# A four-network graph kernel: sums that are copied into the matmul banks first, deeper buffers, and loads and splits moved into neighbouring blocks

## The chip, the core and the metric

The kernel runs on one core of a Trainium2 chip. A core has five engines with a queue each: TensorE (PE; its weight loads are listed as PEld), VectorE (DVE), ScalarE (ACT), GpSimd (POOL) and SyncE (SP, which here only issues DMAs). GpSimd also issues the indirect DMAs (gathers and scatters). All of them meet in an on-chip memory of 128 partitions; TensorE writes into eight banks of its own, which VectorE and ScalarE read and write. Sixteen DMA engines move data to and from the main memory. The metric is the time of one execution on the device, in microseconds (us).

## What is computed

A graph has 18870 nodes with 256 features each, in float32, and 9435 edges sorted by destination. Four small graph networks run one after the other, each with a residual add. The reference, cut down:

```python
h = maximum(layernorm(x), 0);  x = x + L0(h)      # 4 conv layers, then x @ post_w + post_b
h = maximum(layernorm(x), 0);  x = x + L1(h)      # pruned weights; msg = w * (h @ W.T)[src]; segment_sum by dst
h = maximum(layernorm(x), 0);  x = x + L2(h)      # 2 relational layers over 10 basis matrices, below
h = maximum(layernorm(x), 0);  x = x + L3(h)      # below

def rgcn_layer(h, basis, comp, loop_w, bias):     # network 2, twice
    msg = sum_b comp[etype, b] * (h[src] @ basis[b]) * enorm
    return segment_sum(msg, dst) + bias + h @ loop_w
# L2: e = relu(layer1(h)); e = relu(layer2(e)); return layernorm(e + h) * ln_g + ln_b

# L3: m = relu(h[src] + h[dst] + edge_attr)
#     s = segment_sum(m, src) + segment_sum(m, dst) + (1 + eps) * h
#     s = relu(batchnorm(s @ W1)); return relu(batchnorm(s @ W2))
```

The four are called network 0 to network 3 here, as in the code (L0 to L3); network 2 is thus the third one.

## The kernel before, in words

Nodes are taken in 37 steps (`NODE_STEPS`) of `KT` = 4 tiles of 128 nodes, edges in 37 steps (`EDGE_STEPS`) of `KC` = 2 chunks of 128 edges; there are `NC` = 74 chunks. The program is a row of some thirty blocks. In a block every engine has its own list of instructions, tied together by semaphores; between blocks there is a barrier for all engines. `walk` and `run_steps` write a block's software pipeline: each engine gets pairs of (lag, function), and in step t the function with lag k works on step t-k. `first(s, ring)` guards the waits for a buffer that comes free.

What matters here, in order of time in the profile:

- `load_all` (L685) is a block that only loads; `split_in_two` (L1002, L1004) is a block in which VectorE rounds a float32 matrix to a high part and forms the low part, since the basis products run as three products of rounded parts.
- `carry_over` is the block that mends sums of nodes whose edges lie in two chunks: it reads the last row of each chunk (L652), subtracts the bias (L659), turns it through TensorE (L666), copies it (L661), and GpSimd adds it to the table with an indirect DMA that accumulates (L671). It runs five times, with the tags l1, l2c1, l2c2, l3c and l3sc.
- `nodes_l0`: the node pass after network 0. Ahead of it stand a block that loads the biases, one that makes index maps, and one that loads its weight.
- `l1_edges` computes network 1's messages, and `sum_edges` (tag l1s) sums them: ScalarE weighs a matrix (L1383), TensorE multiplies (L1394), VectorE adds the bias into `res` (L1405), SyncE stores; `seg`, `res`, banks and semaphores are in rings of two.
- `l2_edges`, for each of two layers, loads and splits the basis (2.9 MB with the loop weight for layer 1), then runs its edge loop, then `carry_over`.
- `nodes_l2` is the node pass of network 2. It starts with two loads of single key fields (L1718) that only network 3 needs. For a step GpSimd gathers, for each node, the sums of network 1 and of both layers of network 2 (L1739, 3 x 256 numbers) and adds the first to x (`join`, L1748); VectorE and ScalarE normalize; TensorE transposes (`turn`, L1044), multiplies by W1 and adds the second sum, transposed, by matmuls with the identity (`hide`, L1770, L1772); ScalarE keeps the result (L1795, L1801); TensorE adds the third sum by a matmul of the identity with it and multiplies by W2 (`project`, L1783, L1785). A 128-column float32 matmul runs as two passes. VectorE forms V (`mix`, L1829) and its statistics, ScalarE normalizes (L468), VectorE multiplies by g and adds x (`add`, L1837, L1840); GpSimd adds the bias b (L1752).
- `l3_edges` has two passes over the edges, by destination and by source, with its carry blocks.
- `nodes_l3` loads and splits its weights W2 and W1 in blocks of their own. Its first pass makes H = relu(norm(x)) * (1+eps) + sums: SyncE loads x (`ne_X`, L2120) and dense sums (`ne_S`, L2121), GpSimd gathers (`ne_Gd`, L1030), VectorE takes statistics (L447) and makes H (`make`, L2147, L2152), TensorE turns H and forms its Gram matrix (L2169, L1044). All are in rings of two, and the load of step s waits for the make of step s-2. A short block on the Gram matrix follows (gram block below), then the two dense layers and the last loop (tag ng).

## Time and profile before

| | us |
|---|---|
| median of 3 executions | 4591.83 (4588.98 to 4594.52) |
| profiled execution, its own time | 4591.46 |
| its span | 4589.8 |
| end of network 0's layers; first load of `nodes_l0`'s block | 912.8; 923.4 |
| `sum_edges` of network 1 | 1386.4 to 1449.3 |
| its carry block; load; split; layer 1's edges | to 1464.0; 1475.4; 1485.4; 2114.7 |
| carry block; load; split; layer 2's edges | to 2129.6; 2140.2; 2149.1; 2713.0 |
| carry block; load of `nodes_l2`; `nodes_l2` | to 2727.5; 2733.4; 3223.8 |
| `l3_edges` with both carry blocks | to 3671.8 |
| load W2, split; load, split W1 | to 3676.5, 3678.8; 3684.4, 3686.7 |
| first pass of `nodes_l3`; gram block | to 4012.5; 4023.8 |
| two dense layers; scale; last loop | to 4449.1; 4452.7; 4589.6 |

Each time is the point in the trace at which SyncE leaves a block. TensorE is busy 3590.0 us (78% of the span), VectorE 2785.4, GpSimd 1991.9, ScalarE 1672.0. These are sums over stages with different limits, and a block has to be read by its own windows, waits and timelines. In these a row begins with its start in the span and its duration, then engine, line, operation, and what it writes and reads; in square brackets stands how long the engine had been idle and what ended that. SPq and POOLq are the engines' queues. TensorE's rows group passes: x8 are eight.

### The profile page before, as it was taken

The page shows a single profiled execution, that of the slowest core. Times are in us where ns is not written, and L with a number is a line of the kernel's source. Part 1 is how long each engine was busy: PE and PEld are TensorE (multiplying, and loading weights), DVE is VectorE, ACT ScalarE, POOL GpSimd, SP SyncE. Part 2 cuts the span into 40 slices and gives each one's busy share as a digit, 9 for nine tenths or more (in the row PEclk, how much of TensorE's full clock was granted, in tenths as well). Part 3 has the DMA queues.
Part 4 walks back from the last instruction along what each step waited for, and adds up shares of the span by engine and source line. Part 5 has one row for each costly group of instructions (what it writes and reads, how often), then busy time and mean ns, then how long its engine had stood idle before and what let it go on. Part 6 is the DMA issues. An engine that isn't in the chain of part 4 may idle for free. (4 is left out here: it accounts for less than half of the span.)

```text
span 4589.8 us, 64176 instructions
## 1 busy us (share of the span) xinstructions
PE 3590.0 (78%) x17336; PEld 2832.9 (62%) x17336; DVE 2785.4 (61%) x7597; ACT 1672.0 (36%) x3980; POOL 1991.9 (43%) x1837
## 2 busy tenths in 40 slices
PE   4959988878883899995999958999223547699985
PEld 3846666567752788884888846777111345578864
DVE  6767766577763676764666635887454345555553
ACT  1526433367772221210101104555342033355553
POOL 0523644477560555542444427774675534300000
PEclk6969999977797999997999979999555677899995
DMA  2824544466533222212111127664454666500019
GB/s 77 289 51 129 141 127 128 125 181 185 146 87 115 58 68 65 66 59 63 33 37 37 37 53 233 221 225 133 151 165 154 219 174 180 163 0 0 0 51 286
DMA packets 425784, 541.07 MB, mean 118 GB/s; under 512 B 72747, under 2 KB 367606, under 8 KB 425468
## 3 DMA queue, kind: packets, MB, share of 16 engines
q1 hardware_dynamic: 346077, 323.32, 21.9%
q0 software_dynamic: 79520, 215.56, 17.5%
q8 instruction: 80, 1.31, 0.1%
q14 instruction: 107, 0.88, 0.1%
HBM read 322.97 MB, written 215.73 MB: 117 GB/s over the span
## 5 line engine op out<-in xcount | busy, mean ns | idle before, releaser
L1648 DVE SCALAR_TENSOR_TENSOR l2e_M<-psum,coef,l2e_M 128x256 f32<-128x256 f32 x1332 | 581.1, 479 | 286.4 <-PE psum L1550 261.3
L1550 PE MATMUL psum<-l2e_Bhigh,l2e_gThigh 128*128 128x512 f32 x1480 | 581.3, 393 | 8.5 <-DVE l2e_M L1648 8.5
L1550 PE MATMUL psum<-l2e_Blow,l2e_gThigh 128*128 128x512 f32 x1480 | 578.1, 391 | 0.0
L1550 PE MATMUL psum<-l2e_Bhigh,l2e_gTlow 128*128 128x512 f32 x1480 | 577.5, 390 | 0.0
L1582 ACT ACTIVATE l2e_gThigh<-psum 128x512 fp32r<-128x512 f32 x74 | 44.2, 598 | 895.5 <-PE psum L1526 895.5
L1506 POOL TENSOR_TENSOR l2e_Mlow<-l2e_M,l2e_Mhigh 128x512 fp32r<-128x512 f32 x74 | 95.5, 1290 | 536.7 <-ACT l2e_Mhigh L1599 536.7
L967 PE MATMUL psum<-l_W,l_aggT 128*128 128x256 f32 x1184 | 324.6, 397 | 0.0
L1550 PEld LDWEIGHTS psum<-l2e_Bhigh,l2e_gThigh 128*128 128x128 f32 x1480 | 278.9, 188 | 67.1 <-DVE l2e_M L1648 11.1
L1550 PEld LDWEIGHTS psum<-l2e_Bhigh,l2e_gTlow 128*128 128x128 f32 x1480 | 278.5, 188 | 58.5
L1550 PEld LDWEIGHTS psum<-l2e_Blow,l2e_gThigh 128*128 128x128 f32 x1480 | 278.8, 188 | 55.7
L834 POOL DMA_INDIRECT l_G<-sums,sorted_rec x222 | 231.5, 1043 | 150.5 <-PE psum L954 103.3
L2169 PE MATMUL psum<-ne_H 128*128 128x257 f32 x592 | 184.4, 479 | 131.3 <-DVE ne_H L2152 130.4
L2169 PEld LDWEIGHTS psum<-ne_H 128*128 128x128 f32 x592 | 141.9, 246 | 168.3 <-DVE ne_H L2152 99.4
L1975 PE MATMUL psum<-l_M,l_seg 128*128 128x256 f32 x148 | 76.3, 672 | 216.0 <-ACT l_seg L1957 216.0
L967 PEld LDWEIGHTS psum<-l_W,l_aggT 128*128 128x128 f32 x1184 | 204.3, 193 | 34.4 <-issue 0.4
L447 DVE BATCH_NORM_STATS2 l_n_st<-l_G 128x6 f32<-128x256 f32 x370 | 135.6, 416 | 145.6 <-DMA l_G<-x,sorted_rec 131.4
L1030 POOL DMA_INDIRECT ne_Gd<-sums,slot_of x148 | 139.9, 946 | 192.1 <-DVE ne_H L2152 136.2
L1052 PE MATMUL psum<-na_W,na_yT 128*128 128x256 f32 x592 | 183.5, 478 | 37.9 <-ACT na_yT L1153 37.9
L1975 PEld LDWEIGHTS psum<-l_M,l_seg 128*128 128x128 f32 x148 | 43.5, 324 | 248.2 <-ACT l_seg L1957 135.8
L1877 POOL DMA_INDIRECT l_G<-x,sorted_rec x148 | 149.8, 1012 | 80.7 <-issue 44.8
L1478 POOL DMA_INDIRECT l2e_G<-node_sums,map x148 | 141.8, 958 | 98.5 <-POOLq L998 54.7
L1052 PEld LDWEIGHTS psum<-na_W,na_yT 128*128 128x128 f32 x592 | 142.0, 246 | 67.4 <-ACT na_yT L1153 28.0
(448 smaller groups left out, 9286.0 us busy)
## 6 DMA issues: line engine op xcount, KB each, us to landing
sums<-R SPq DMA_DIRECT2D x148, 256.0 KB
node_sums<-zero SPq DMA_DIRECT2D x1, 18944.0 KB
dense_sums<-zero SPq DMA_DIRECT2D x1, 18944.0 KB
na_X<-in_x SPq DMA_DIRECT2D x37, 512.0 KB, 5.2
x<-na_X SPq DMA_DIRECT2D x37, 512.0 KB, 3.6
node_sums<-l2e_res SPq DMA_DIRECT2D x74, 256.0 KB, 2.1
nd_X<-x SPq DMA_DIRECT2D x37, 512.0 KB, 3.6
x<-nd_X SPq DMA_DIRECT2D x37, 512.0 KB, 3.3
```

Of the source, the lines that this page charges most:

```text
L447: nc.vector.bn_stats(self.st[:, par, k, :], tile[:, k, :]).then_inc(self.sampled, 1)
L834: nc.gpsimd.indirect_dma_start(out=G[:, g % 4, j, :], out_offset=None, in_=tables[i - 1] if i else A["x"], in_offset=bass.IndirectOffsetOn ...
L967: nc.tensor.matmul(out, aggT[:, g % 2, 2 * j + h, :], W[:, i % 2, h, :], start=h == 0, stop=False)
L1030: nc.gpsimd.indirect_dma_start(out=G[:, r, j, :], out_offset=None, in_=table, in_offset=bass.IndirectOffsetOnAxis(ap=slot_of[:, s * KT + j ...
L1052: ins = nc.tensor.matmul(C.bank[banks + k // 2][:, (k % 2) * D:(k % 2 + 1) * D], xT[:, h, k * P:(k + 1) * P], W[:, h, :], start=h == 0, st ...
L1478: nc.gpsimd.indirect_dma_start(out=G[:, par, j, :], out_offset=None, in_=flat, in_offset=bass.IndirectOffsetOnAxis(ap=C.map3[layer - 1][:, ...
L1506: nc.gpsimd.tensor_tensor(Mp[1][:, par, :, :], M[:, par, :, :], Mp[0][:, par, :, :], ALU.subtract).then_inc(mlow, 1)
L1550: ins = nc.tensor.matmul(C.bank[1 + (i + 2 * par) % 4][:, :], gT[x][:, par, 2 * j + h, :], B[y][:, h, 2 * p:2 * p + 2, :].rearrange("p b d ...
L1648: ins = nc.vector.scalar_tensor_tensor(out=out, in0=bank, scalar=c, in1=out, op0=ALU.mult, op1=ALU.add)
L1877: nc.gpsimd.indirect_dma_start(out=G[:, r, f * KC + j, :], out_offset=None, in_=x3, in_offset=edge_index(C, s * KC + j, field)).then_inc(g ...
L1975: ins = nc.tensor.matmul(C.bank[par][:, j * D:(j + 1) * D], seg[:, par, j, :], M[:, r, j, :], start=True, stop=True)
L2169: nc.tensor.matmul(C.bank[h][:, 0:D + 1], H[:, r, k, h * P:(h + 1) * P], H[:, r, k, :], start=first(s, 1) and k == 0, stop=last_step(s, n) ...
```

## The change

Names and lines of the new kernel differ from those above by some tens of lines; the functions keep their names.

- `nodes_l2`: the bank pairs 4 to 7 are written once by TensorE at the start (16 matmuls, `opened`). In each step ScalarE copies the third gathered sum into the banks (`seed`), and the products with W2 add to it; the matmuls with the identity in `project` are gone. In `hide` the second sum is transposed into the banks first, in transpose mode, and the products with W1 add to it. `project` waits for `seeded` in place of `valued`. The weights and biases are loaded behind the second load of x, in the same block. The two loads of keys are gone.
- `l3_edges` loads whole records of 32 bytes for the keys (two loads, each chunk a row of 4 KB), takes the key field with two copies and turns it with two transposes.
- `carry_over` reads the head row of each chunk too, VectorE adds it, and the indirect DMA writes without accumulating. It can also carry a list of splits: ScalarE makes the high parts and VectorE the low ones, and SyncE issues a late load.
- Network 2's basis: one half is loaded at the start of `l1_edges` (for layer 1) or of layer 1's edge loop (for layer 2), the other in the carry block, and both are split there. The blocks of their own are gone.
- `nodes_l0`: its weights are loaded behind its first load of x and the biases at its end; the index maps are made by VectorE at the end of network 0.
- `sum_edges`: rings of four.
- `nodes_l3`: x and gathered sums in rings of four, `S` in a ring of two with its load two steps later than that of x, `make` two steps and `copy` three steps after the load. The load of W2 and both splits move into the gram block, on ScalarE and GpSimd.

```diff
 def carry_over(...)
-        tail = m.sb(f"{tag}_tail", [P, D])
-        more = m.sb(f"{tag}_more", [P, D])
+        tail, head, more = (m.sb(f"{tag}_{x}", [P, D]) for x in ("tail", "head", "more"))
...
+                sp.dma_start(head[0:NC, :], ends[0]).then_inc(read, 16)
                 sp.dma_start(table[ZROW:ZROW + 1, :], bias[0:1, :]).then_inc(zero, 16)
+                if late:
+                    late(sp)
...
-                nc.vector.tensor_copy(more[0:NC, :], C.bank[0][0:NC, 0:D]).then_inc(copied, 1)
+                nc.vector.tensor_tensor(more[0:NC, :], C.bank[0][0:NC, 0:D], head[0:NC, :], ALU.add).then_inc(copied, 1)
+                for i, (whole, high, low) in enumerate(split):
+                    dve.wait_ge(rounded, i + 1)
+                    nc.vector.tensor_tensor(low, whole, high, ALU.subtract).then_inc(cut, 1)
+
+            @block.scalar
+            def _(act):
+                for (whole, high, low), here in zip(split, raw):
+                    act.wait_ge(*here)
+                    nc.scalar.activation(high, whole, ACT.Copy).then_inc(rounded, 1)
...
-                                             in_=more[0:NC, :], in_offset=None, compute_op=ALU.add).then_inc(added, 16)
+                                             in_=more[0:NC, :], in_offset=None).then_inc(put, 16)
...
 def sum_edges(...)
-        seg = m.sb(f"{tag}_seg", [P, 2, KC, P])
-        res = m.sb(f"{tag}_res", [P, 2, KC, D])
+        seg = m.sb(f"{tag}_seg", [P, 4, KC, P])
+        res = m.sb(f"{tag}_res", [P, 4, KC, D])
...
 def nodes_l2(...)
-                for keys, row in ((C.skey, 0), (C.nkey, 1)):
-                    sp.dma_start(keys[:, :], rec_s[row:EP + row, R_SRC].rearrange("(c p) -> p c", p=P),
-                                 allow_slow_non_contiguous=True).then_inc(C.keyed, 16)
...
+                    if s == 1:
+                        for tile, name in ((b, "l2_b"), (g, "l2_g")):
+                            sp.dma_start(tile[:, :], A[name].broadcast_to([P, D])).then_inc(ready, 16)
+                        for tile, name in ((W1, "l2_lw1"), (W2, "l2_lw2")):
+                            sp.dma_start(tile[:, :, :], A[name].rearrange("(h p) d -> p h d", p=P)).then_inc(ready, 16)
...
+                for bank in range(4, 8):
+                    for k in range(4):
+                        ins = nc.tensor.matmul(C.bank[bank][:, k * P:(k + 1) * P], C.ident[:, :], C.ident[:, :], start=k == 0, stop=k == 3)
+                    ins.then_inc(opened, 1)
...
                     for q in range(2):
+                        for k in range(KT):
+                            nc.tensor.matmul(C.bank[2 + q][:, k * P:(k + 1) * P], G[:, s % RG, k, 1, q * P:(q + 1) * P], C.ident[:, :],
+                                             is_transpose=True, start=k == 0, stop=False)
                         for h in range(2):
-                            nc.tensor.matmul(C.bank[2 + q][:, :], W1[:, h, q * P:(q + 1) * P], eT[:, s % 2, h, :], start=h == 0, stop=False)
-                        for k in range(KT):
-                            ins = nc.tensor.matmul(C.bank[2 + q][:, k * P:(k + 1) * P], G[:, s % RG, k, 1, q * P:(q + 1) * P], C.ident[:, :],
-                                                   start=False, stop=k == KT - 1)
+                            ins = nc.tensor.matmul(C.bank[2 + q][:, :], W1[:, h, q * P:(q + 1) * P], eT[:, s % 2, h, :], start=False, stop=h == 1)
...
-                    if s >= 2:
-                        pe.wait_ge(valued, s - 1)
+                    pe.wait_ge(seeded, s + 1)
...
-                        nc.tensor.matmul(out, C.ident[:, :], G[:, s % RG, k, 2, :], start=True, stop=False)
...
+                def seed(s, r):
+                    if s >= 2:
+                        act.wait_ge(valued, s - 1)
+                    else:
+                        act.wait_ge(opened, 4)
+                    act.wait_ge(got[s % RG], arrived(s, RG, KT))
+                    nc.scalar.activation(C.banks(4 + 2 * (s % 2), 2, KT), G[:, s % RG, :, 2, :], ACT.Copy).then_inc(seeded, 1)
...
-                         (5, lambda s, r: n2.root(nc, act, s, s % 2))])
+                         (5, lambda s, r: n2.root(nc, act, s, s % 2)), (3, seed)])
...
 def nodes_l3(...)
-            X3, S = mt.sb("ne_X3", [P, 2, KT, D]), mt.sb("ne_S", [P, 2, KT, D])
-            Gd = mt.sb("ne_Gd", [P, 2, KT, D])
+            X3, S = mt.sb("ne_X3", [P, 4, KT, D]), mt.sb("ne_S", [P, 2, KT, D])
+            Gd = mt.sb("ne_Gd", [P, 4, KT, D])
...
-                    run_steps(sp, n, [(0, load)])
+                    run_steps(sp, n, [(2, load_sums), (0, load)], 4)
...
-                    run_steps(dve, n, [(1, lambda s, r: norm.finish(nc, dve, s, r)), (0, stats), (1, make)])
+                    run_steps(dve, n, [(1, lambda s, r: norm.finish(nc, dve, s, r % 2)), (2, make), (0, stats)], 4)
...
+                        nc.gpsimd.tensor_tensor(Wp[1][:, :, :], W[:, :, :], Wp[0][:, :, :], ALU.subtract).then_inc(cut, 1)
...
+            def carry_and_split(tag, layer, loop):
+                with ExitStack() as half:
+                    raw[1:] = [Mem(nc, half).sb(f"l2_raw1_{layer}", [P, 10, D])]
+                    carry_over(nc, C, tag, 0, sums[:, layer - 1, :], biases[:, layer - 1, :], flat, C.fix3[layer - 1],
+                               loop + [(raw[h][:, :, :], B[0][:, h, :, :], B[1][:, h, :, :]) for h in range(2)],
+                               [(rawL_in, 16)][:len(loop)] + [(raw_in[h], 16 * layer) for h in range(2)], lambda sp: basis_rows(sp, layer, 1))
+            carry_and_split("l1", 1, [(rawL[:, :, :], L[0][:, :, :], L[1][:, :, :])])
+            l2_edges(nc, C, A, 1, XS, sums, biases[:, 1, :], B, L, attr_d, lambda sp: basis_rows(sp, 2, 0))
```

On TensorE, one step and a half in the middle of `nodes_l2`, before (L1785 and L1783 are `project`, L1770 and L1772 `hide`, L1044 `turn`):

```order
L1783 MATMUL psum<-nd_G,ident 128x256
L1785 MATMUL psum<-nd_W,nd_hT 128x256 x2
L1783 MATMUL psum<-nd_G,ident 128x256
L1785 MATMUL psum<-nd_W,nd_hT 128x256 x2
L1783 MATMUL psum<-nd_G,ident 128x256
L1785 MATMUL psum<-nd_W,nd_hT 128x256 x2
L1770 MATMUL psum<-nd_eT,nd_W 128x512 x2
L1772 MATMUL psum<-ident,nd_G 128x128 x4
L1770 MATMUL psum<-nd_eT,nd_W 128x512 x2
L1772 MATMUL psum<-ident,nd_G 128x128 x4
L1044 MATMUL psum<-ident,nd_E 128x128 x8
```

and now (L1826 `project`, L1813 and L1816 `hide`, L1069 `turn`):

```order
L1816 MATMUL psum<-nd_eT,nd_W 128x512 x2
L1069 MATMUL psum<-ident,nd_E 128x128 x8
L1826 MATMUL psum<-nd_W,nd_hT 128x256 x8
L1813 MATMUL psum<-ident,nd_G 128x128 x4
L1816 MATMUL psum<-nd_eT,nd_W 128x512 x2
L1813 MATMUL psum<-ident,nd_G 128x128 x4
L1816 MATMUL psum<-nd_eT,nd_W 128x512 x2
```

The matmuls with the gathered sum as the moving operand are gone from `project`, and in `hide` those with the identity stand ahead of the products.

On ScalarE, one step of `nodes_l2`, before (L455 roots, L1795 keeps the hidden product, L1801 the transpose, L468 normalizes):

```order
L455 ACTIVATE nd_n_sd<-nd_n_mv,eps 128x4 x2
L1795 ACTIVATE nd_hT<-psum 128x1024
L1801 ACTIVATE nd_eT<-psum 128x1024
L468 ACTIVATE nd_X<-nd_V,nd_n_bias,nd_n_scale 128x256 x4
L468 ACTIVATE nd_E<-nd_X,nd_n_bias,nd_n_scale 128x256 x4
L455 ACTIVATE nd_n_sd<-nd_n_mv,eps 128x4 x2
```

and now:

```order
L456 ACTIVATE nd_n_sd<-nd_n_mv,eps 128x4 x2
L1861 ACTIVATE psum<-nd_G 128x1024
L1836 ACTIVATE nd_hT<-psum 128x1024
L1842 ACTIVATE nd_eT<-psum 128x1024
L469 ACTIVATE nd_X<-nd_V,nd_n_bias,nd_n_scale 128x256 x4
L469 ACTIVATE nd_E<-nd_X,nd_n_bias,nd_n_scale 128x256 x4
L456 ACTIVATE nd_n_sd<-nd_n_mv,eps 128x4 x2
```

The copy into the banks (L1861) stands behind the roots and ahead of the two copies out of the banks.

On SyncE, from the carry block behind network 1 to the start of layer 1's edge loop, before (L118 and the branches are block ends with their barriers):

```order
L652 DMA l_tail<-node_sums 74x256
L653 DMA node_sums<-layer_bias 1x256
L649 UNCONDITIONAL_BRANCH
L118 ISA x3
L682 UNCONDITIONAL_BRANCH
L685 DMA l2e_raw<-in_l_basis 128x10x256 x2
L685 DMA l2e_rawL<-in_l_lw 128x2x256
L681 UNCONDITIONAL_BRANCH
L118 ISA x2
L1663 UNCONDITIONAL_BRANCH
```

and now:

```order
L655 DMA l_tail<-node_sums 74x256
L656 DMA l_head<-node_sums 74x256
L657 DMA node_sums<-layer_bias 1x256
L2530 DMA l_raw_1<-in_l_basis 128x10x256
L652 UNCONDITIONAL_BRANCH
L118 ISA
L1696 UNCONDITIONAL_BRANCH
L2530 DMA l_raw<-in_l_basis 128x10x256
```

The second half of the basis stands in the carry block, and the block with loads (L682 to L685) and its barriers are gone; the load at the end is the first half for layer 2.

## Rows read from the trace of the kernel before

**Rows 1.** Windows: stretch, its us, engines' busy us (x), PEclk, DMA share, GB/s
```profile
1386.00:1449.00 63.00, 39.53 (x148) 26.54 (x148) 25.58 (x37) 25.52 (x74) 0.00 (x0) 0.96 0.45 154
2850.00:3100.00 250.00, 244.66 (x1192) 186.13 (x1191) 203.51 (x492) 133.28 (x256) 179.61 (x129) 1.00 0.68 223
3240.00:3520.00 280.00, 76.32 (x148) 43.48 (x148) 140.60 (x461) 118.53 (x288) 211.22 (x210) 0.50 0.53 163
3687.00:4012.00 325.00, 216.75 (x888) 176.51 (x888) 166.23 (x445) 122.71 (x222) 139.94 (x148) 0.80 0.65 179
4453.00:4590.00 137.00, 71.39 (x296) 57.35 (x296) 45.30 (x37) 55.79 (x74) 0.00 (x0) 0.51 0.91 283
```

**Rows 2.** Timeline before the first node pass: start us, us, engine line op
```profile
913.03 0.36 SPq L685 DMA_DIRECT2D layer_bias<-in_l_b  x1
...
923.47 2.46 SPq L1084 DMA_DIRECT2D na_X<-in_x  x4
```

**Rows 3.** Timeline behind network 1: load and split of the basis
```profile
1464.28 1.07 SPq L685 DMA_DIRECT2D l2e_raw<-in_l_basis  x2
...
1475.54 1.49 DVE L1002 CAST l2e_Bhigh<-l2e_raw 128x2560 fp32r<-128x2560 f32 x1 [20.10 <-PEq L681]
1477.07 2.83 DVE L1004 TENSOR_TENSOR l2e_Blow<-l2e_raw,l2e_Bhigh 128x2560 fp32r<-128x2560 f32 x1
...
1486.19 0.98 POOL L1478 DMA_INDIRECT l2e_G<-node_sums,map  x1 [28.12 <-POOLq L998]
```

**Rows 4.** Timeline of one step of the node pass of network 2
```profile
2903.88 2.34 POOL L1748 TENSOR_TENSOR nd_X<-nd_X,nd_G 128x1024 f32<-128x1024 f32 x1 [2.26 <-DVE nd_X L1840]
...
2905.38 0.86 PEld L1772 LDWEIGHTS psum<-ident,nd_G 128*128 128x128 f32 x7 [0.24 <-issue]
...
2910.01 1.02 ACT L1801 ACTIVATE nd_eT<-psum 128x1024 f32<-128x1024 f32 x1
...
2911.35 0.41 PEld L1783 LDWEIGHTS psum<-nd_G,ident 128*128 128x128 f32 x2
...
2913.01 1.23 DVE L1837 TENSOR_TENSOR nd_X<-nd_X,nd_g 128x1024 f32<-128x1024 f32 x1 [1.97 <-ACT nd_X L468]
...
2915.66 2.34 POOL L1748 TENSOR_TENSOR nd_X<-nd_X,nd_G 128x1024 f32<-128x1024 f32 x1 [2.27 <-DVE nd_X L1840]
```

**Rows 5.** Timeline ahead of the node pass of network 3, SyncE's queue
```profile
3672.14 7.19 SPq L685 DMA_DIRECT2D ne_W<-in_l_w  x2
...
3686.75 0.38 SPq L2120 DMA_DIRECT2D ne_X<-x  x1
```

**Rows 6.** DMA issues at 901.70 and 1455.74: the last number is us to landing
```profile
sums<-l_fix,fix_row POOLq DMA_INDIRECT x1, 4.6
...
node_sums<-l_more,fix POOLq DMA_INDIRECT x1, 7.8
```

**Rows 7.** Waits from 1390 to 1440: us in total, times, longest us
```profile
DVE l1s_res L1405 <- DMA node_sums<-l1s_res: 25.8, 30, 1.6
```

**Rows 8.** Timeline of the start of the node pass of network 2
```profile
2733.96 6.78 SPq L1718 DMA_DIRECT2D nkey<-rec_s  x1
...
2758.67 2.33 POOL L1748 TENSOR_TENSOR nd_X<-nd_X,nd_G 128x1024 f32<-128x1024 f32 x1 [14.71 <-DMA nd_X<-x]
```

**Rows 9.** Timeline in the first node pass: a gather behind an add
```profile
936.27 1.23 DVE L1112 TENSOR_TENSOR na_Y<-na_Y,na_G 128x1024 f32<-128x1024 f32 x1 [3.35 <-DMA na_G<-sums,slot_of]
936.34 1.99 POOL L1030 DMA_INDIRECT na_G<-sums,slot_of  x1 [0.16 <-issue]
```

**Rows 10.** Waits from 3720 to 3980, node pass of network 3
```profile
DVE ne_n_st L447 <- DMA ne_X<-x: 115.2, 30, 4.4
```

**Rows 11.** Timeline of one step of the node pass of network 3
```profile
3853.52 1.28 DVE L2147 SCALAR_TENSOR_TENSOR ne_S<-ne_X,ne_eps,ne_S 128x1024 f32<-128x1024 f32 x1
...
3856.42 0.94 POOL L1030 DMA_INDIRECT ne_Gd<-sums,slot_of  x1 [3.93 <-DVE ne_H L2152]
...
3857.67 0.95 POOL L1030 DMA_INDIRECT ne_Gd<-sums,slot_of  x1 [0.31 <-issue]
```

235 lines of the change are left out of this document (139 added, 96 removed).

## The prediction, made before the changed kernel was run

> **What bounds the kernel now.** The page puts TensorE at 78% of the span, but that is a mean over some thirty blocks that run one after the other, so each block is read by itself. The table of windows shows the kinds. In the node pass of network 2 TensorE is full (244.66 of 250 us, granted clock 1.00). In the first node pass of network 3 no engine and no queue is (216.75 of 325 us on TensorE, DMA share 0.65). In the block that sums network 1's edges TensorE works 39.53 of 63 us. In the last loop the DMA engines are full (0.91 at 283 GB/s) [rows 1]. Between these lie short blocks in which most engines are idle. The chain of waits names only the last loop, so I use the waits and timelines of the blocks that are changed.
>
> **Loads and splits that had blocks of their own.** After network 0, loads and maps with their barriers stand from 913.03 to the next pass's first load at 923.47 [rows 2]. The maps go into the wait at network 0's end and the loads behind other work: -10.5. The loads and splits of the basis run from 1464.28 to the first gather at 1486.19 [rows 3]; the carry block ahead of them began at 1449.3. Now one half is loaded a stage ahead and the other while the carry works. ScalarE rounds 2560 elements in an estimated 2.65 us each half (a 1024-element copy takes 1.02 [rows 4]), VectorE 2.83 for the low part [rows 3]. Loading 1.3 MB should take half of the 11 us that 2.88 MB took (1464.28 to 1475.54), then 2.65, 2.83 and a barrier: 13.4 us where 36.1 stood, -22.7. For layer 2, 34.4 becomes 13.4: -21. The early halves (2.9 MB in all) may hold up first gathers by 0 to 8 us: +4. The load before the node pass of network 2, 2727.5 to 2733.4: -5.9. The load and the splits of network 3's weights, 7.0 and 2.3 us of the time from the load at 3672.14 to the first load of the pass at 3686.75 [rows 5], move beside an 11.3 us block of small chained steps on other engines: -9.3; if that cover is short, 1 or 2 of it come back.
>
> **Carry blocks.** Five of them end with an indirect write. The adding one takes 7.8 us from issue to landing, a plain one of the same shape at the end of network 0 takes 4.6 [rows 6]. The 3.2 us are saved, less 0.3 for a second small read: -2.9 each. Two are in the 13.4 above, three count: -8.7.
>
> **Summing network 1's edges.** VectorE waits 25.8 us, 30 times, for the store that frees its buffer [rows 7]; 37 steps take 62.9 us, 1.70 each. With four buffers the store's 2 us are hidden; TensorE's 39.53 us of 63 [rows 1] are 1.07 a step. I take 1.27 a step: -16 (10 to 20).
>
> **The node pass of network 2, start.** Two loads of single keys stand in SyncE's queue ahead of the first node loads, and GpSimd's first add waits 14.71 us for these [rows 8]. Keys leave: the first add comes 10.6 us after the block's start, not 25.2: -14.6. The later pass gets whole records and about 2.4 us more before its first step, beside gathers that it waits for anyway: 0.
>
> **The same pass, steady state.** Adds of one step and the next start at 2903.88 and 2915.66: 11.78 us. TensorE has no gap but 0.48. In each half of `hide` eight passes against the identity take 0.86 (seven in the row, one ahead of it). In `project` a group of six equal passes (2911.35, the next at 2912.64) takes 1.29, its two against the identity 0.43 [rows 4]. As transposes of one pass the first halve: 2 x 0.43 = -0.86. The others, 4 x 0.43, go: -1.72. TensorE then needs 11.3 - 2.6 = 8.7. ScalarE gets one copy of 1024 elements into the banks (1.02 by L1801 [rows 4]), 6.3 (133.28 / 21.2) to 7.3, and has slack. **What is late next** is a ring over two engines: GpSimd's add of 2.34, then VectorE's statistics, mix, second statistics, multiply (1.23) and add, for which GpSimd's next add waits 2.27 [rows 4]. Without VectorE's wait of 1.97 for ScalarE in it, that ring takes 11.78 - 1.97 = 9.8 us. GpSimd's own work is 179.61 us in 21.2 steps, 8.5, and 1.0 of issue gaps [rows 1]: 9.5. A thing holds it up, though: a gather issued at 936.34, just behind a VectorE add of two buffers at 936.27, took 1.99 instead of 0.95 [rows 9]. In the ring's new phase multiply and add fall on the third and fourth gather, so I add one hold of 0.8: **10.6 us** (bounds 9.8 and 11.9). That gives 1.17 x 30 = -35 and, with some 11 us in the last steps, which now wait for TensorE, and the 14.6 of its start, it makes -60 for the pass (-26 to -84). The Trainium skill ("SBUF — State Buffer", "Who interferes with whom") infers that such an add takes only the read side of the port shared with GpSimd while a gather's descriptors need the write side. By that rule there is no hold, the ring runs at 9.8 and the time is 29 us lower; the row of 1.99 us speaks against it.
>
> **The node pass of network 3.** One period is a round trip: VectorE's make ends, SyncE issues the load of x, the statistics wait up to 4.4 us for it, 30 times [rows 10], and GpSimd waits 3.93 for the same make [rows 11]. That is 325.8 us in all, 8.55 a step. With four buffers of x and of gathered sums the trip spreads over four steps. Next come GpSimd, four gathers 1.25 apart (3856.42, 3857.67) = 5.0; VectorE, 166.23 us in 38 steps, 4.4, and some 0.9 of waits for ScalarE's root = 5.3; TensorE, 216.75 us / 38 steps at a clock of 0.80, 4.6 at full; and DMA, where a step's 1.57 MB (three tiles of 0.52) at the last loop's 283 GB/s are 5.55 (179 GB/s x 8.55 us is 1.53 MB) [rows 1, 11]. Four limits so near to each other don't all run at their bounds: **5.9** (5.3 to 6.8). The first make comes 5.6 earlier too: 325.8 becomes about 231, -95 (-60 to -117).
>
> **The sum.** 10.5 - 4 + 16 + 22.7 + 21 + 8.7 + 5.9 + 9.3 + 60 + 95 = 245. The profiled execution took 4591.46 us, 0.4 under the median of 4591.83, and both round to 4346 after it.
>
> **Rivals.**
> A. *The node pass of network 2 keeps its period*, since VectorE's two adds hold all of GpSimd's gathers: 1.97 is given back as 4 x 0.5. For it: [rows 9] and that the ring, unlike now, would have no gap between add and gathers. Against it: a hold shifts the gathers into the gap. Price +35 to +45: 4381 to 4391.
> B. *The pass of network 3 gains less*: GpSimd's gathers wait behind VectorE's two adds of every step (two holds of 0.8 on 5.0: 6.6 to 6.8) or full DMA queues stretch each load. +33: 4379. Here belongs that the change doesn't do what it says: the dense sums keep two buffers, so their load still waits for the make two steps back. That trip, 0.9 + 4 + 2.5 over two steps, is 3.7 a step and binds only if a load took twice as long.
> C. *All at the bounds*: 9.8 and 5.3. 4346 - 29 - 22 = 4295.
> D. *Slower*: TensorE's clock. It is full in the pass of network 2 while TensorE is busy without a break, 0.80 in the pass of network 3 where it is busy two thirds, and 0.50 in the edges of network 3 where it works 76 of 280 us [rows 1]. The change gives the first pass breaks and makes more of it transposes. At half clock its 8.7 become 17.4, +6.8 x 37 = +250, and the 4.6 of the pass of network 3 become 9.2, 3.3 over the 5.9 forecast, +120: 4716. It decides for slower when both passes fall under a granted clock of about 0.57; at 0.80 the first runs at 10.9, a mere +11: 4357. The Trainium skill ("TensorE: Matmul & The Clock Gate", "Part 4: PE-mode transpose") says that transposes don't count as work for the clock in the same way. By that rule the pass falls to 0.8, with the 10.9 and 4357 above; against it, 8 of the passes of each step are transposes of E0 already, at 1.00.
>
> **How the numbers follow.** Forecast with its small terms' errors (4315 to 4370) 0.60; A 0.14; B 0.12; C 0.08; D 0.03 as slower, and 0.03 for mixes that end near the old time (clock and holds in both passes). A and B together give 4420. Range 4292 to 4422, with a tenth beyond on the high side and a few hundredths below. A measurement of this kernel can tell 0.2%, 9 us, from no change: faster 0.95, same 0.02, slower 0.03.
>
> **What the new profile would show.** Starts of L1748's successor 10.6 apart, first gather of a step near 0.95 and one near 1.8 (held), VectorE waiting for no level of ScalarE; TensorE 8.7 of 10.6 busy at 1.00. In the pass of network 3, steps of 5.9 at a DMA share of 0.9 and none of the 4.4 us waits. The carry blocks with splits 13.4 us, the plain ones 11.8. The sum is wrong if a clock under 0.9 shows in the pass of network 2, if gathers there all take over 1.3, or if the DMA share of the pass of network 3 stays under 0.8 with VectorE and GpSimd waiting for loads.

## The result and the profile after

| | us |
|---|---|
| before, median of 4 executions | 4593.18 (4588.98 to 4595.95) |
| changed, median of 4 executions | 4396.19 (4392.19 to 4399.72) |
| ratio | 0.9572, 95% interval 0.9555 to 0.9588 |
| span of the profiled execution, before and changed | 4589.8 and 4394.4 |

The change makes the kernel 4.3% faster. The forecast was 4346 in a range of 4292 to 4422: the sign is right, the time lies in the range, and 50 us of the 245 forecast did not come. The time is above the 4315 to 4370 which the forecast itself, without its rivals, stood for. Where the 50 us are is read best from the times at which SyncE leaves the blocks (us that each part took):

| part | before | changed | gain | forecast |
|---|---|---|---|---|
| bias, map and weight blocks ahead of `nodes_l0` | 10.5 | none | 10.5 | 10.5 |
| `nodes_l0` | 338.9 | 332.4 | 6.5 | 0 |
| `sum_edges` of network 1 | 62.9 | 39.4 | 23.5 | 16 |
| carry, load, split for layer 1 | 36.1 | 17.1 | 19.0 | 22.7 |
| carry, load, split for layer 2 | 34.5 | 16.7 | 17.8 | 21 |
| `l1_edges` and both `l2_edges` loops | 1303.4 | 1308.9 | -5.5 | -4 |
| plain carry blocks, three | 43.7 | 39.8 | 3.8 | 8.7 |
| load ahead of `nodes_l2` | 5.9 | none | 5.9 | 5.9 |
| `nodes_l2` | 490.4 | 447.0 | 43.5 | 60 |
| `l3_edges`, first pass | 300.2 | 314.8 | -14.6 | 0 |
| loads and splits ahead of `nodes_l3` | 14.9 | 5.8 | 9.1 | 9.3 |
| `nodes_l3`, first pass | 325.8 | 265.5 | 60.2 | 95 |
| `nodes_l3`, two dense layers | 425.3 | 413.5 | 11.8 | 0 |

The rest (network 0, second pass of `l3_edges`, gram block, last loop) adds some 4 us. Three parts gave less than forecast by 35, 16 and 15 us and the carry blocks by 12; `sum_edges` gave 7.5 more, and two parts of which nothing was expected gave 18.

Two of the parts move by themselves. In the runs below whose code for it is that of the changed kernel, `nodes_l0` took 331.9 to 338.8 us and the first pass of `nodes_l3` 254.3 to 267.5; the changed kernel profiled once more gave 332.4 and 263.5.

The windows of the changed kernel (stretch, its us, busy us of PE, PEld, DVE, ACT, POOL with counts, granted clock, DMA share, GB/s) are, in the order `sum_edges`, `nodes_l2`, first pass of `l3_edges`, first pass of `nodes_l3`:

```profile
1368.00:1407.00 39.00, 35.16 (x148) 30.10 (x148) 25.58 (x37) 25.32 (x74) 0.00 (x0) 0.91 0.73 249
2760.00:3020.00 260.00, 219.90 (x931) 150.68 (x930) 255.00 (x535) 170.73 (x302) 206.32 (x141) 0.95 0.74 237
3125.00:3410.00 285.00, 76.33 (x148) 43.51 (x148) 144.07 (x480) 122.12 (x296) 209.20 (x206) 0.50 0.51 158
3563.00:3828.00 265.00, 190.76 (x888) 158.78 (x888) 169.53 (x448) 117.78 (x222) 149.84 (x148) 0.87 0.84 220
```

They answer to [rows 1]. `sum_edges` is now TensorE's. In `nodes_l2` TensorE has fallen from full to 219.90 of 260 us, and VectorE is the full one, 255.00 of 260. In the pass of `nodes_l3` the DMA share rose from 0.65 to 0.84, at only 220 GB/s.

**`nodes_l2`.** One pair of steps in the timeline of the changed kernel (start, us, engine, line and operation; brackets: idle before it, and what ended that):

```profile
2905.49 1.19 DVE L1887 TENSOR_TENSOR nd_X<-nd_X,nd_g 128x1024 f32<-128x1024 f32 x1
...
2908.12 2.35 POOL L1783 TENSOR_TENSOR nd_X<-nd_X,nd_G 128x1024 f32<-128x1024 f32 x1 [2.39 <-DVE nd_X L1890]
...
2908.36 2.13 DVE L463 SCALAR_TENSOR_TENSOR nd_n_bias<-nd_n_mv,nd_n_scale 128x4 f32<-128x4 f32 x1
2910.43 2.35 POOL L1789 TENSOR_TENSOR nd_X<-nd_X,nd_b 128x1024 f32<-128x1024 f32 x1
...
2915.20 1.19 DVE L1887 TENSOR_TENSOR nd_X<-nd_X,nd_g 128x1024 f32<-128x1024 f32 x1
...
2915.45 1.77 POOL L1774 DMA_INDIRECT nd_G<-node_sums,slot_of  x1 [0.31 <-issue]
...
2917.52 0.95 POOL L1774 DMA_INDIRECT nd_G<-node_sums,slot_of  x1 [0.30 <-issue]
...
2917.77 0.16 DVE L463 SCALAR_TENSOR_TENSOR nd_n_bias<-nd_n_mv,nd_n_scale 128x4 f32<-128x4 f32 x1
...
2918.05 5.12 DVE L463 SCALAR_TENSOR_TENSOR nd_n_bias<-nd_n_mv,nd_n_scale 128x4 f32<-128x4 f32 x1
...
2918.49 2.36 POOL L1783 TENSOR_TENSOR nd_X<-nd_X,nd_G 128x1024 f32<-128x1024 f32 x1
2920.80 2.34 POOL L1789 TENSOR_TENSOR nd_X<-nd_X,nd_b 128x1024 f32<-128x1024 f32 x1
...
2923.20 2.08 ACT L469 ACTIVATE nd_X<-nd_V,nd_n_bias,nd_n_scale 128x256 f32<-128x256 f32 x4 [3.87 <-DVE nd_n_bias L463]
```

L1783 is the first add of GpSimd (L1748 in [rows 4]), L1789 its second, L463 the small VectorE instruction that makes the bias of the normalization, 128x4 from two inputs in the on-chip memory. With no add beside it, it takes 0.16 (2917.77). Here it takes 2.13 in one step, until the first GpSimd add ends. In the next it takes 5.12: it begins 0.44 ahead of the first add, while GpSimd issues a gather, and ends with the second. So VectorE looks busy while it waits, and ScalarE's normalization waits 3.87 for it. The first adds start 10.37 and 11.92 apart in turn, 11.14 in the mean, against 11.78 before and 10.6 forecast. The hold that was forecast is there too: the third gather (2915.45) takes 1.77 behind the VectorE multiplication at 2915.20.

The kernel before has the same held instruction, 0.24 behind the add at 2903.88 of [rows 4]:

```profile
2904.12 2.12 DVE L462 SCALAR_TENSOR_TENSOR nd_n_bias<-nd_n_mv,nd_n_scale 128x4 f32<-128x4 f32 x1
```

The start of the pass: the first add begins 14.3 us after the block, not 10.6, since the gathers land 8.7 us after issue beside the early loads.

**`nodes_l3`, first pass.** DMA issues of the changed kernel from 3600 to 3800, the last number is the median us from issue to landing, and the waits there:

```profile
ne_S<-dense_sums SPq DMA_DIRECT2D x30, 512.0 KB, 7.4
ne_X<-x SPq DMA_DIRECT2D x30, 512.0 KB, 11.0
ne_Gd<-sums,slot_of POOLq DMA_INDIRECT x121, 7.1
```

```profile
POOL ne_Gd L1055 <- DVE ne_H L2212: 43.9, 14, 7.5
DVE ne_n_st L448 <- DMA ne_X<-x: 34.0, 14, 4.5
```

[rows 10] had 30 waits of up to 4.4 us for x; now there are 14, up to 4.5. A load of x lands 11.0 us after its issue, where it took 3.7 before. Four or five steps of 5.0 to 5.4 us follow each other, and then three or four of 6 to 12: four buffers run full, then dry. The mean is 6.7 us, forecast 5.9.

**`l3_edges`, first pass.** The start in the changed kernel:

```profile
3099.74 0.26 SPq L2041 DMA_DIRECT2D l_recs_here<-rec_s  x1
3100.05 0.32 SPq L2041 DMA_DIRECT2D l_recs_following<-rec_s  x1
...
3118.91 0.95 POOL L1930 DMA_INDIRECT l_G<-x,sorted_rec  x1 [0.30 <-issue]
3119.12 0.27 DVE L1952 CAST l_key_lines<-l_recs_here 74x128 f32<-74x128 int32 x1 [23.05 <-DMA l_recs_following<-rec_s]
...
3133.78 0.99 POOL L1936 DMA_INDIRECT by_src<-l_M,sorted_rec  x1 [13.93 <-ACT l_M L2009]
```

The two loads of whole records are issued by 3100.4; the keys are there at 3119.1, 19 us later. GpSimd has issued its sixteen gathers of four steps by 3119.9 and then waits 13.93 for the first messages, where it waited 0.90 before the change. That is 13 of the 14.6 us lost.

**The carry block behind network 1**, changed kernel:

```profile
1407.72 0.28 SPq L655 DMA_DIRECT2D l_tail<-node_sums  x1
...
1413.85 0.42 DVE L665 TENSOR_TENSOR l_tail<-l_tail,layer_bias 74x256 f32<-74x256 f32 x1 [9.05 <-DMA l_head<-node_sums]
...
1416.22 4.27 POOL L686 DMA_INDIRECT node_sums<-l_more,fix  x1 [66.97 <-DVE l_more L667]
1416.44 2.81 DVE L670 TENSOR_TENSOR l_Blow<-l_raw,l_Bhigh 128x2560 fp32r<-128x2560 f32 x1
1417.33 2.34 ACT L676 ACTIVATE l_Bhigh<-l_raw 128x2560 fp32r<-128x2560 f32 x1 [6.94 <-DMA l_raw<-in_l_basis]
```

The write that no longer accumulates takes 4.27 us to issue: it begins 0.2 us ahead of a VectorE subtraction of 2560 elements with two inputs, and ends 1.2 us after it. In the last carry block, which splits nothing, the same write takes 1.34. The tail and the head arrive 6.1 us after the first issue, where the tail alone needed 3.9.

### The profile page after: what moved, and what is told of

Its sections match the earlier page's. It is cut to its first block and busy times, and to the rows that moved or that the text cites. A ratio compares the mean times of both kernels' runs of the same rounds, so it can differ in the third digit from the quotient of the medians.

```text
span 4394.4 us, 62809 instructions
## 1 busy us (share of the span) xinstructions
PE 3464.5 (79%) x16778; PEld 2734.9 (62%) x16778; DVE 2821.2 (64%) x7590; ACT 1716.7 (39%) x4024; POOL 2021.1 (46%) x1839
## 5 line engine op out<-in xcount | busy, mean ns | idle before, releaser
L1583 PE MATMUL psum<-l_Bhigh,l2e_gThigh 128*128 128x512 f32 x1480 | 582.6, 394 | 8.3 <-DVE l2e_M L1681 8.3
L1583 PE MATMUL psum<-l_Blow,l2e_gThigh 128*128 128x512 f32 x1480 | 578.6, 391 | 0.0
L1583 PE MATMUL psum<-l_Bhigh,l2e_gTlow 128*128 128x512 f32 x1480 | 578.0, 391 | 0.0
L1583 PEld LDWEIGHTS psum<-l_Bhigh,l2e_gThigh 128*128 128x128 f32 x1480 | 279.5, 189 | 66.7 <-DVE l2e_M L1681 10.8
L1583 PEld LDWEIGHTS psum<-l_Bhigh,l2e_gTlow 128*128 128x128 f32 x1480 | 279.0, 189 | 59.0
L1583 PEld LDWEIGHTS psum<-l_Blow,l2e_gThigh 128*128 128x128 f32 x1480 | 279.4, 189 | 55.5
L2229 PE MATMUL psum<-ne_H 128*128 128x257 f32 x592 | 159.1, 428 | 85.1 <-DVE ne_H L2212 85.0
L2229 PEld LDWEIGHTS psum<-ne_H 128*128 128x128 f32 x592 | 124.2, 215 | 113.8 <-DVE ne_H L2212 64.4
L2034 PEld LDWEIGHTS psum<-l_M,l_seg 128*128 128x128 f32 x148 | 43.5, 324 | 241.9 <-ACT l_seg L2013 128.5
L1826 PE MATMUL psum<-nd_W,nd_hT 128*128 128x256 f32 x592 | 153.4, 417 | 38.6 <-ACT nd_hT L1836 38.6
L456 ACT ACTIVATE l_n_sd<-l_n_mv,eps 128x2 f32<-128x2 f32 (+1 forms) x222 | 64.6, 291 | 296.2 <-DVE l_n_mv L451 296.2
```

What stands on the lines that cost most here:

```text
L1583: ins = nc.tensor.matmul(C.bank[1 + (i + 2 * par) % 4][:, :], gT[x][:, par, 2 * j + h, :], B[y][:, h, 2 * p:2 * p + 2, :].rearrange("p b d ...
L1826: ins = nc.tensor.matmul(out, xT[:, h, k * P:(k + 1) * P], W2[:, h, :], start=False, stop=h == 1, skip_group_check=True)
L2034: ins = nc.tensor.matmul(C.bank[par][:, j * D:(j + 1) * D], seg[:, par, j, :], M[:, r, j, :], start=True, stop=True)
L2229: nc.tensor.matmul(C.bank[h][:, 0:D + 1], H[:, r, k, h * P:(h + 1) * P], H[:, r, k, :], start=first(s, 1) and k == 0, stop=last_step(s, n) ...
```

## The experiments

My theory after this comparison had four parts: (1) the pass of `nodes_l3` is bound by the DMA engines, not by GpSimd's held gathers; (2) VectorE's small two-input instruction, held by GpSimd's adds, sets the steps of `nodes_l2`; (3) loads of 74 rows are slow, for the keys and for tail and head; (4) VectorE's splits hold the carry blocks' write. Each edit is against the changed kernel unless said otherwise. A ratio is to the kernel before timed beside the run. That took 4586.82 us beside the first four runs, 4573.59 beside the next four and 4588.23 beside the last four, so totals in us are compared only within such a group; otherwise the stages and the ratios count.

**No dense loads.** 

```diff
-                        sp.dma_start(S[:, r % 2, :, :], rows(dense, s, KT)).then_inc(sread[r % 2], 16)
+                        if first(s, 2):
+                            sp.dma_start(S[:, r % 2, :, :], rows(dense, s, KT)).then_inc(sread[r % 2], 16)
```

> The changed kernel, but the first node pass of network 3 loads the dense sums only for its first two steps (so it adds old sums afterwards; a third of the pass's bytes is gone). The changed kernel's pass takes 265.5 us: steps of 5.1 us with three of 7 to 12 after every six or so, while the DMA share is 0.90. Theory DMA: the queues can't carry 1.57 MB a step, so with 1.05 MB the long steps vanish and every step takes 5.1 to 5.3, the pass about 205 us. Rival GpSimd: gathers held behind VectorE's adds set the pass; nothing of that changes, the pass stays at 255 to 265.

Measured: the pass takes 218.1 us, 4350.92 in all. The makes are 4.9 to 6.6 us apart (one 7.0, the last 2.6), 5.4 in the mean. The steps of 8 to 12 are gone, though the pass is 13 us over the 205 expected.

**No gathers.**

```diff
-                    walk(n, [(0, gather)], 4)
+                    walk(4, [(0, gather)], 4)
```

(with the wait for a free buffer left out, and VectorE's wait for gathers kept for the first four steps only)

> The changed kernel, but the first node pass of network 3 gathers only for its first four steps (it adds old rows afterwards); the loads of x and of the dense sums stay. Bytes fall by a third as in the run without dense loads, and GpSimd has nothing to do. Theory DMA: the same as there, 5.0 to 5.2 a step, the pass 195 to 205 us. Rival GpSimd: only this run, not the one without dense loads, gets fast.

Measured: 209.4 us, 4337.36 in all; from the third make on they are 4.9 to 5.3 apart, the last 2.6. The pass is 4 us over the 195 to 205 expected. The windows of this stretch without dense loads:

```profile
3580.00:3760.00 180.00, 153.89 (x779) 129.47 (x780) 148.94 (x397) 101.38 (x193) 134.88 (x135) 0.97 0.96 194
```

and without gathers:

```profile
3580.00:3760.00 180.00, 163.12 (x847) 137.55 (x846) 156.62 (x412) 109.40 (x206) 0.00 (x0) 1.00 0.64 200
```

Taking a third of the bytes away makes the pass 47 or 56 us faster, whichever third it is and whether GpSimd works or not. The rival that gathers held behind VectorE set the pass would have kept the first of the two at 255 or more. What remains without gathers, 5.1 a step, is VectorE with its turn to ScalarE: it is busy 156.62 of 180 us and otherwise waits up to 0.4 a step for ScalarE's root, while TensorE, busy 163.12, waits for VectorE's H in nearly every step. Without dense loads DMA still adds a little, eight waits of up to 1.9 for x in 140 us, and the queues are still at a share of 0.96 at 194 GB/s, against 0.64 at 200 GB/s without gathers. So a byte that is gathered costs the DMA engines more of their time than one that is loaded in order, and here lay my error: I had divided the bytes of a step by the 283 GB/s of the last loop, which gathers nothing.

**Key rows.**

```diff
-                    sp.dma_start(tile[0:NC, :, :], rec_s[row:EP + row, :].rearrange("(c p) k -> c p k", p=P)).then_inc(keyed, 16)
+                    for a, z in ((0, 64), (64, NC)):
+                        sp.dma_start(tile[a:z, :, :], rec_s[row + a * P:row + z * P, :].rearrange("(c p) k -> c p k", p=P)).then_inc(keyed, 16)
```

> The changed kernel, with each load of 74 whole-record rows of 4 KB at the start of network 3's edges cut into two, of 64 and of 10 rows. In the changed kernel these 148 rows of 4 KB start one after the other over 18 us, the keys land 19 us after issue and GpSimd waits 13.9 us for the first messages. Theory rows: 74 rows spread over few DMA engines, 64 rows over all; keys land in 4 to 6 us, the first pass over the edges falls from 314.8 to about 300 us. Rival queues: the loads are late because gathers and attribute loads run beside them; then nothing changes.

Measured: 4379.38, ratio 0.9546 (0.9530 to 0.9562); the pass over the edges takes 299.5 us instead of 314.8. Its start:

```profile
3096.74 1.09 SPq L2042 DMA_DIRECT2D l_recs_here<-rec_s  x2
...
3097.87 1.01 SPq L2042 DMA_DIRECT2D l_recs_following<-rec_s  x2
...
3102.47 0.27 DVE L1952 CAST l_key_lines<-l_recs_here 74x128 f32<-74x128 int32 x1 [9.40 <-DMA l_recs_following<-rec_s]
...
3117.74 0.99 POOL L1936 DMA_INDIRECT by_src<-l_M,sorted_rec  x1 [0.87 <-ACT l_M L2009]
```

The same bytes to the same place land 5.7 us after the first issue instead of 19, though gathers and attribute loads run beside them as before. The rival falls. In the changed kernel's trace the two loads are 148 packets of 4 KB which start over 18 us, never more than 4 under way at once. Cut, the same 148 start within 3.3 us, with up to 19 under way. So 74 rows were moved with little in parallel; which row counts are moved so was not tried.

**One input.**

```diff
-        nc.vector.scalar_tensor_tensor(out=self.bias[:, par, :], in0=self.mv[:, par, :, 0], scalar=-1.0,
-                                       in1=self.scale[:, par, :], op0=ALU.mult, op1=ALU.mult).then_inc(self.ready, 1)
+            for k in range(self.K):
+                ins = nc.vector.tensor_scalar(self.bias[:, par, k:k + 1], self.mv[:, par, k, 0:1], self.scale[:, par, k:k + 1], -1.0, ALU.mult, ALU.mult)
+            ins.then_inc(self.ready, 1)
```

(in both normalizations of `nodes_l2`; the new form stands in a branch that only they take)

> The changed kernel, but in the node pass of network 2 the small instruction that makes the normalization's bias (128x4, two inputs in the on-chip memory) is written as four of one input each with a scalar from a column. In the changed kernel it takes 2.13 us in one step and 5.11 in the next, as long as GpSimd's adds run. Theory hold: it is the second input that makes VectorE wait for GpSimd's adds; the four take under 0.2 us each, steps go from 11.14 to between 9.8 and 10.5 us, the pass from 447.0 to between 410 and 427. Rival: VectorE is held by any instruction during GpSimd's adds, or the steps follow from TensorE and ScalarE; then no change.

Measured: 4370.66, ratio 0.9527 (0.9512 to 0.9543); `nodes_l2` takes 423.4 us, 23.5 less, and the steps are 10.39 without alternation. A step of it, and the window:

```profile
2850.52 1.74 POOL L1779 DMA_INDIRECT nd_G<-node_sums,slot_of  x1 [0.30 <-issue]
...
2853.51 0.58 DVE L465 TENSOR_SCALAR nd_n_bias<-nd_n_mv,nd_n_scale 128x1 f32<-128x1 f32 x4
2853.53 2.37 POOL L1788 TENSOR_TENSOR nd_X<-nd_X,nd_G 128x1024 f32<-128x1024 f32 x1
...
2855.94 1.41 DVE L448 BATCH_NORM_STATS2 nd_n_st<-nd_X 128x6 f32<-128x256 f32 x4 [1.85 <-POOL nd_X L1788]
...
2860.90 1.74 POOL L1779 DMA_INDIRECT nd_G<-node_sums,slot_of  x1 [0.31 <-issue]
```

```profile
2760.00:3020.00 260.00, 223.01 (x1004) 155.16 (x1003) 208.75 (x729) 182.58 (x325) 232.74 (x152) 1.00 0.81 253
```

The four small instructions take 0.58 together and lie beside GpSimd's add as if it weren't there; VectorE's statistics now wait 1.85 for that add with nothing else in the way. GpSimd's four gathers with their gaps, its two adds and one hold of 0.8 make 10.4: GpSimd is the limit now. VectorE is busy 208.75 of 260 us, not 255.00. So both directions of the hold are real. The edit changed the shape as well, from 128x4 to 128x1, but it is the second input that counts: in the changed kernel 17 reciprocals of 128x4, with one input, began beside a GpSimd add in this pass and none took over 0.18, and VectorE's statistics, 128x256 with one input, took 0.40 to 0.43 each, beside an add and elsewhere.

**The old computation in `nodes_l2`.** The diff of `hide`, `project`, `seed` and `opened` undone; the loads stay as changed.

> The changed kernel with the node pass of network 2 computing as before (no copy into the banks, identity matmuls back in both places, none at the start), its loads as changed. Theory TensorE: TensorE is full again, steps of 11.78 us against a mean of 11.14, and the last steps wait for it again: the pass goes from 447.0 to 475 to 481 us. Rival VectorE: the steps are set by VectorE and GpSimd in both, so the pass stays at 447 to 452.

Measured: 4424.16, ratio 0.9672 (0.9654 to 0.9690); the pass takes 479.3 us and the steps 11.78. Its window:

```profile
2760.00:3020.00 260.00, 254.68 (x1235) 193.28 (x1234) 212.00 (x508) 137.08 (x264) 186.92 (x133) 1.00 0.68 224
```

TensorE is full at clock 1.00, as in [rows 1]. So of the 43.5 us that this pass gained, 32.3 are the computation's and 11 the loads'.

**Only the copy into the banks.** `hide` is as before, the rest as changed:

```diff
                         for h in range(2):
-                            ins = nc.tensor.matmul(C.bank[2 + q][:, :], W1[:, h, q * P:(q + 1) * P], eT[:, s % 2, h, :], start=False, stop=h == 1)
+                            nc.tensor.matmul(C.bank[2 + q][:, :], W1[:, h, q * P:(q + 1) * P], eT[:, s % 2, h, :], start=h == 0, stop=False)
+                        for k in range(KT):
+                            ins = nc.tensor.matmul(C.bank[2 + q][:, k * P:(k + 1) * P], G[:, s % RG, k, 1, q * P:(q + 1) * P], C.ident[:, :],
+                                                   start=False, stop=k == KT - 1)
```

> The changed kernel with only its half for the third sum (ScalarE's copy into the banks); in `hide` the identity matmuls stand behind the products again and run in two passes, so TensorE needs 9.6 us a step instead of 8.7. Theory hold (VectorE's small instruction waits for GpSimd's adds, and the period is 11.91 and 10.37 in turn): 9.6 is below both, the pass stays at 447 to 449 us. Rival: TensorE's order still matters, and the pass goes to 455 or more.

Measured: the pass takes 448.0 us, with the same 10.37 and 11.92 in turn. The transposes in `hide` add 1 us to this change; the copy does the rest, and then the hold is the limit.

**Carry blocks and rows.** The key rows are cut here too, as above.

```diff
-                dve.wait_ge(read, 32)
+                ahead = max(len(split) - 1, 0)
+                for i, (whole, high, low) in enumerate(split[:ahead]):
+                    dve.wait_ge(rounded, i + 1)
+                    nc.vector.tensor_tensor(low, whole, high, ALU.subtract).then_inc(cut, 1)
+                dve.wait_ge(read, 64)
...
-                sp.dma_start(tail[0:NC, :], ends[P - 1]).then_inc(read, 16)
-                sp.dma_start(head[0:NC, :], ends[0]).then_inc(read, 16)
+                for a, z in ((0, 64), (64, NC)):
+                    sp.dma_start(tail[a:z, :], ends[P - 1][a:z]).then_inc(read, 16)
+                    sp.dma_start(head[a:z, :], ends[0][a:z]).then_inc(read, 16)
```

> The changed kernel with three edits: in the carry blocks VectorE makes the low parts whose high parts are ready ahead of the tail's subtraction, so that only the last one can meet GpSimd's indirect write; the reads of 74 tail and head rows are cut into 64 and 10 rows; and the key rows as in the run before. In the changed kernel the write behind network 1 took 4.27 us to issue beside a VectorE subtraction of 2560 elements, against 1.34 in the block without one, and the two reads took 6.1. Theory hold and rows: the write is issued in 1.3 us, the reads take 3.5 to 4; the two blocks with splits go from 17.1 and 16.7 to 12 to 13, the other three fall by 1.5 to 2.5; with the keys' 15, -28 to -32 in all, 4365 to 4370. Rival: the write is slow because of the basis load beside it; then the blocks with splits fall by 2 at most.

Measured: 4365.6, ratio 0.9541 (0.9523 to 0.9559). By the ratio this can't be told from the key rows alone (0.9546, 0.9530 to 0.9562), so the blocks have to show it: those with splits take 14.6 and 14.3 us (from 17.1 and 16.7), the others 11.3, 11.9 and 10.6 (from 13.6, 13.5 and 12.7). The block behind network 1:

```profile
1416.37 2.83 DVE L668 TENSOR_TENSOR l_Blow<-l_raw,l_Bhigh 128x2560 fp32r<-128x2560 f32 x1 [1.53 <-ACT l_Bhigh L683]
1419.11 0.41 DVE L670 TENSOR_TENSOR l_tail<-l_tail,layer_bias 74x256 f32<-74x256 f32 x1
...
1421.48 1.37 POOL L693 DMA_INDIRECT node_sums<-l_more,fix  x1 [66.38 <-DVE l_more L672]
1422.60 2.34 ACT L683 ACTIVATE l_Bhigh<-l_raw 128x2560 fp32r<-128x2560 f32 x1 [6.27 <-DMA l_raw<-in_l_basis]
1424.97 2.83 DVE L677 TENSOR_TENSOR l_Blow<-l_raw,l_Bhigh 128x2560 fp32r<-128x2560 f32 x1 [3.80 <-ACT l_Bhigh L683]
```

The write takes 1.37 again, with no VectorE subtraction beside it. The rival, the basis load, falls by the changed kernel's own rows: ScalarE took up the loaded half at 1417.33, and the write was being issued until 1420.49. The plain blocks' 1.5 to 2.3 are the rows'. The blocks with splits are 1.6 and 1.3 over the 12 to 13 I expected. The low part made ahead keeps VectorE until 1419.2, so that the tail's subtraction starts later, and the last low part, which ends at 1427.8, now ends the block; the write landed 4.9 us after its issue, at 1426.4.

**The kernel before with late weights.** This edit is against the kernel before: the blocks with network 3's split weights, and their place in the on-chip memory, are moved behind the first pass.

```diff
-        W1p, W2p = ([m.sb(f"ne_{w}{part}", [P, k, k2], F32R) for part in ("high", "low")] for w, k, k2 in (("W1", 2, 2 * D), ("W2", 4, D)))
...
             tiles.close()
+            W1p, W2p = ([Mem(nc, ctx).sb(f"ne_{w}{part}", [P, k, k2], F32R) for part in ("high", "low")] for w, k, k2 in (("W1", 2, 2 * D), ("W2", 4, D)))
```

> The kernel before, only that network 3's split weights are placed in the on-chip memory behind the large tile T (and loaded and split there), as in the changed kernel. In the two dense layers of network 3 TensorE's passes start 0.234 us apart before the change and 0.227 after it, both at full clock and with the same instructions, which makes 11.8 us of this change. Theory placement: the passes here start 0.227 apart and these layers take 413 to 414 us instead of 425. Rival: something else in the program; 0.234 and 425.

Measured: the two layers take 413.4 us where the kernel before has 425.3. 100 us of them in windows (the number behind PE busy counts passes), in the kernel before:

```profile
4100.00:4200.00 100.00, 100.00 (x431) 80.32 (x429) 57.48 (x81) 55.82 (x81) 0.00 (x0) 1.00 0.00 0
```

in the changed kernel:

```profile
3950.00:4050.00 100.00, 100.00 (x443) 82.81 (x442) 58.64 (x83) 58.28 (x85) 0.00 (x0) 1.00 0.00 0
```

and in this one:

```profile
4150.00:4250.00 100.00, 100.00 (x443) 82.80 (x442) 59.29 (x84) 56.63 (x82) 0.00 (x0) 1.00 0.00 0
```

431 passes against 443 in 100 us, at clock 1.00 and with no idle time in any. Where the tiles lie decides it; which of them has to lie where was not tried. In this run the first pass of `nodes_l3`, with its instructions unchanged but its tiles moved, took 315.6 us where the kernel before has 325.8, and a load of x landed in 3.4 us and not 3.7. It is one profile, so how much of the 60.2 gained there is the place of tiles stays open.

**The changed kernel again, and the mends together.** The key rows, the carry edits and the one-input form at once.

> The changed kernel itself, timed beside the versions below on the same chip: 0.957 of the time before by the first measurement (interval 0.9555 to 0.9588).

> The changed kernel with the three mends together: the one-input form of the normalization's bias in the node pass of network 2 (23.5 us alone), key rows in loads of 64 and 10, and carry blocks with the low parts ahead of the tail and reads of 64 and 10 rows. If they are independent, -23.5 -14 -11 = -48 against the changed kernel, 1.1% of it; if the pass of network 2, which starts earlier against its stores, gives something back, between -35 and -45.

Measured side by side: the changed kernel 4389.9, ratio 0.9563 (0.9550 to 0.9576); with the mends 4347.66, ratio 0.9479 (0.9466 to 0.9492). That is 42 us less, 1.0%, clear of both intervals, 6 short of the 48 expected if the three are independent, and between the 35 and 45 expected if something is given back. The mended stages keep what they gained alone: `nodes_l2` 423.3, the pass over the edges 302.5, carry blocks 14.8, 14.2, 11.5, 11.9 and 10.7.

**The one-input form after network 0 too.**

> The same with the one-input form in the node pass after network 0 too, where the two-input form takes up to 2.13 us beside GpSimd's add. Theory hold: VectorE and ScalarE come earlier there as well; but TensorE is the busiest engine there (about 88 of 100 us at a granted clock of 0.81 to 0.88) with 9 us a step, so 0 to -15 us. Rival: three more small instructions a step on VectorE lengthen its own path, and it gets 2 to 8 us slower.

Measured: 4339.01, ratio 0.9454 (0.9441 to 0.9467), the fastest version. But `nodes_l0` itself took 336.3 us here, against 338.8 in the run before and 332.4 in the changed kernel, whose code for it is the same as that run's; the granted clock there went with it (0.84, 0.80, 0.85). The other differences of the two profiles lie in stages with the same code. So the whole program was no slower for it, and what the edit does to `nodes_l0` stays open. That it is the fastest can't be put down to the edit.

**No multiplication.**

```diff
-                    nc.vector.tensor_tensor(x, x, spread(g, KT), ALU.mult).then_inc(scaled, 1)
-                    dve.wait_ge(scaled, s + 1)
```

> The version with the three mends, without the multiplication by the norm's weight in the node pass of network 2 (its result lacks that factor). With the one-input form its steps took 10.39 us; the third gather of each step takes 1.74 us where the others take 0.95, since VectorE's multiplication of two inputs starts 0.27 us ahead of it. Theory hold the other way round: without the multiplication no gather is held, GpSimd's own work of 9.6 us is the period. Rival: the add that follows takes its place and holds a gather just so; 10.4 again.

Measured: 10.38 a step, the rival's number (the kernel leaves out a factor of the result). The timeline:

```profile
2861.19 1.19 DVE L1900 TENSOR_TENSOR nd_X<-nd_X 128x1024 f32<-128x1024 f32 x1
...
2861.45 1.75 POOL L1786 DMA_INDIRECT nd_G<-node_sums,slot_of  x1 [0.31 <-issue]
...
2864.47 2.37 POOL L1795 TENSOR_TENSOR nd_X<-nd_X,nd_G 128x1024 f32<-128x1024 f32 x1
...
2866.87 1.41 DVE L448 BATCH_NORM_STATS2 nd_n_st<-nd_X 128x6 f32<-128x256 f32 x4 [3.09 <-POOL nd_X L1795]
```

The add moved up to where the multiplication was and holds the third gather for 1.76, from the same distance. The statistics wait 3.1 for GpSimd instead of 1.85: VectorE's work was shortened by 1.2 us a step and the steps stayed. My theory had the limit right (GpSimd) and the cure wrong.

## Why the prediction came out as it did

The time came within the range, but the range was kept by parts that missed in both directions.

- *Blocks removed* (10.5, 5.9, 9.3): they came as 10.5, 5.9 and 9.1. Cover by the gram block held; it grew by 1.1.
- *`sum_edges`*: 23.5 instead of 16. The mechanism was right. The term was sized at 1.27 a step although TensorE's own 1.07 stood beside it; nothing but TensorE was in the way (39.4 us for 37 steps).
- *Carry blocks with splits*: 36.8 instead of 43.7. The step that added up the load of 1.3 MB, "then 2.65, 2.83 and a barrier", left the write out, which ends the block: VectorE's subtraction of two inputs held its issue from 1.37 to 4.27 us, the very hold of [rows 9] that I had used elsewhere.
- *Plain carry blocks*: 3.8 instead of 8.7. The write landed in 4.5 where the adding one took 7.4 to 7.8 (the 3.2 are right), but "less 0.3 for a second small read" was 1.5 to 2.3, as the rows run showed.
- *`nodes_l2`*: 43.5 instead of 60. The steady steps gave 19.4 where 35 were forecast. TensorE's cost was nearly right: at clock 1.00 the one-input version keeps it busy 223.01 of 260 us, 8.9 a step where 8.7 was forecast. The 0.48 of gap taken off there was too much, since [rows 1] has 5.34 us idle in 21.2 steps. The hold of a gather by 0.8 was right, and the ring at 10.4 once nothing else is in it. The step that failed is "Without VectorE's wait of 1.97 for ScalarE in it, that ring takes 11.78 - 1.97 = 9.8 us". That wait was the end of another ring: VectorE's small instruction is held through GpSimd's adds, ScalarE's normalization waits for it, and the multiplication for that. The trace of the kernel before showed it (the line of 2904.12 above), and I had taken its duration for VectorE's business. 10.6 became 11.14. The first add came 3.7 later than forecast, and the last steps gave 13 us where 11 were forecast.
- *The Trainium skill on this pass*. VectorE's two-input instruction of 128x4 took 0.16 alone and 5.12 beside GpSimd's adds, and with one input 0.58 for four. The Trainium skill ("SBUF — State Buffer", "Who interferes with whom") says that a VectorE instruction with two inputs in that memory contends with a GpSimd one that reads it, that one with at most one input, outside the modes that use both ports, does not, and that the shared pair of ports is an exclusive lock. With that the traces agree. The section's inference that such a VectorE instruction doesn't delay a gather's descriptors, by which the time would have been 29 us lower, does not hold here: 0.95 became 1.77, and the write in the carry block 4.27.
- *Rival D, the clock*. It went from 1.00 to 0.95 in `nodes_l2` and rose from 0.80 to 0.87 in `nodes_l3`'s pass; in neither did it bind. Eight more transposes a step came with 0.95, and with 1.00 in the one-input version, whose transposes are the same. By the rule of the Trainium skill ("TensorE: Matmul & The Clock Gate", "Part 4: PE-mode transpose") that transposes don't count in the same way, a fall to 0.8 was possible; it did not come.
- *`l3_edges`*: "The later pass gets whole records and about 2.4 us more before its first step, beside gathers that it waits for anyway: 0" failed. The records came 19 us after issue, not beside the first gathers, and the part lost 14.6.
- *`nodes_l3`, first pass*: 60.2 instead of 95, which is rival B's second half; the 35 lost are near its price of 33. The mechanism (the round trip goes, then four limits near each other) was right, and DMA won. The mis-sized term is the DMA's 5.55 a step: the queues gave 220 to 240 GB/s with a third of the bytes gathered, not 283, so the step became 6.7 us. The first make also came 15.4 us into the block instead of 8.8, probably since loads and gathers of four steps are issued at once and all land late; that was not tried.
- *Not in the sum*: 11.8 us of the two dense layers, which is the place of tiles, and 6.5 of `nodes_l0`. The same code took 331.9 to 338.8 us there in other versions, the longest at the lowest granted clock (0.80), so the cause of the 6.5 stays open. These 18 us are luck. Without them the miss would have been 68 us, and the time near the top of the range.

## What to carry to other kernels

An instruction that looks ten or thirty times longer than its size is waiting, not working: look up what runs beside it before its time goes into a sum, above all VectorE instructions with two inputs beside GpSimd's. Take a bandwidth only from a stretch with the same mix of gathers and plain loads, since the share of DMA time, not GB/s, is what runs out. And when a wait disappears from a ring, follow what made it late before the ring is called shorter.

## What was new about the hardware

- VectorE and GpSimd hold each other in both directions: 128x4 with two inputs took up to 5.12 us beside two GpSimd adds; a gather's issue went from 0.95 to 1.77 and an indirect write's from 1.37 to 4.27 beside VectorE instructions with two inputs. With one input and a column as scalar there was no hold (0.58 for four).
- Two loads of 74 rows of 4 KB took 19 us to land, with at most 4 packets under way at once. Cut into 64 and 10 rows they took 5.7, with up to 19 under way.
- A full TensorE at clock 1.00 did 431 or 443 of the same passes in 100 us, by the place of its tiles: 2.8%.
- 1.05 MB a step, all of it loaded in order, took a share of 0.64 of the DMA engines' time at 200 GB/s; the same amount, half of it gathered row by row, took 0.96 at 194 GB/s.
